# Moving the style images' statistics into the last image of the first attention, in place of a block of their own

## The diff under test

The block with the tag s is gone from `program`. The attention with the tag a gets the style images, and its `timetable` gets new steps for the last image:

- `style_load`, placed 24 slots before the end of the last image: SP issues the four loads at once, into four buffers.
- `style_sum` (four steps, from 10 slots before the end) and `style_mean` (6 slots before the end): DVE sums the images, makes the negative means, and prepares the end part.
- A list of fourteen steps, `STYLE`, placed from 3.6 slots behind the end: shifts (ACT), turns (eight transposes on PE, two copies on ACT), Gram matrices (sixteen instructions on PE, one addition on DVE), and the end part. In the sorted list they stand behind the reciprocal of the last group (3.5) and ahead of the projection of the last image (15.99 and 17.54).

ACT shifts by the column that DVE wrote, so POOL's copy of each mean is gone. PE gets a wait for `style.end_step` ahead of the last projection. The tiles for this are added to `attend`'s, and `cov_style` moves to `program`'s own tiles.

```diff
--- before.py
+++ after.py
@@ -82,6 +82,24 @@
 
 def in_halves(mixed, b, g):
     return mixed and b == 0 and g < 2
+
+
+STYLE = [("style_shift", 0), ("style_shift", 1), ("style_turn", 0), ("style_shift", 2), ("style_turn", 1), ("style_gram", 0), ("style_shift", 3),
+         ("style_turn", 2), ("style_gram", 1), ("style_turn", 3), ("style_gram", 2), ("style_gram", 3), ("style_apart", 0), ("style_end", 0)]
+
+
+class Style:
+
+
+    def __init__(self, sb, sem, x_in, mean, cov):
...
 
 
 def timetable(groups):
@@ -174,6 +192,14 @@
             add(end + when, kind, NB - 1)
         for when, kind in ((0.1, "next_group"), (0.2, "next_factors"), (0.3, "next_z")):
             add(end + place["dsum"] + when, kind, NB - 1)
+    if not mixed:
+        end = NB * size
+        add(end - 24.0, "style_load", NB - 1)
+        for i in range(STYLES):
+            add(end - 10.0 + 0.5 * i, "style_sum", NB - 1, i)
+        add(end - 6.0, "style_mean", NB - 1)
+        for n, (kind, i) in enumerate(STYLE):
+            add(end + 3.6 + 0.05 * n, kind, NB - 1, i)
     return [step for _, _, step in sorted(at)]
 
 
@@ -187,7 +213,7 @@
     return out
 
 
-def attend(nc, tag, groups, shared, W, x_in, xe_in, res_in, out, scratch, scale_s, scale_d, bias, most, final, early=None, nx=None):
+def attend(nc, tag, groups, shared, W, x_in, xe_in, res_in, out, scratch, scale_s, scale_d, bias, most, final, early=None, nx=None, styles=None):
 
 
 
@@ -274,6 +300,9 @@
         by_vector = lambda b, half: b == NB - 1 and half == 1
         sums_in, inverse_ready, inverse_stored = sem("sums_in"), sem("inverse_ready"), sem("inverse_stored")
         wide_ready, norm_done, stored, moved = sem("wide_ready"), sem("norm_done"), sem("stored"), sem("moved")
+        style = None if styles is None else Style(sb, sem, *styles)
+        flipped = [[pairs[p][:, h, :] for h in range(2)] for p in range(2)]
+        gram = [pairs[2][:, p, :] for p in range(2)]
...
@@ -314,6 +343,9 @@
                     for p in range(2):
                         sp.dma_start(nx.ff[p], nx.ff_in[p]).then_inc(nx.ff_loaded[p], 16)
                         sp.dma_start(nx.h[p], nx.h_in[p]).then_inc(nx.h_loaded[p], 16)
+                if kind == "style_load":
+                    for i in range(STYLES):
+                        sp.dma_start(style.x[i][:, :], style.x_in[i]).then_inc(style.loaded[i], 16)
                 if kind == "residual" and res is not None and b < NB:
                     sp.wait_ge(mr_free, mr_n["proj", b - 1, 1])
                     sp.dma_start(res[:, :], res_in[b]).then_inc(res_loaded, 16)
@@ -565,6 +597,37 @@
                         mm = nc.tensor.matmul(po[width * h:width * h + width, :], v, src[:, h, :], start=(kc == 0), stop=(kc == KC - 1),
                                               skip_group_check=True, tile_position=(0, width * h))
                     mm.then_inc(pv_done, 1)
+                if kind == "style_turn":
+                    i = step[2]
+                    if i == 0:
+                        pe.wait_ge(mr_free, mr_n["proj", b, 0] - 1)
+                    pe.wait_ge(style.centred, i + 1)
+                    for half in range(2):
+                        if i > 1:
+                            pe.wait_ge(style.copied, 2 * i + half - 3)
+                        for c in range(4):
+                            at = 512 * half + P * c
+                            mm = nc.tensor.transpose(flipped[i % 2][half][:, P * c:P * c + P], style.xc[i % 2][:, at:at + P], ident)
+                        mm.then_inc(style.turned_ready, 1)
+                if kind == "style_gram":
+                    i = step[2]
+                    if i == 0:
+                        pe.wait_ge(st_free, max(st_n.values()))
+                    pe.wait_ge(style.copied, 2 * i + 2)
+                    if i > 1:
+                        pe.wait_ge(style.added, i - 1)
+                    for c in range(KC):
+                        block_t = style.xt[i % 2][:, c // 4, P * (c % 4):P * (c % 4) + P]
+                        mm = nc.tensor.matmul(gram[i % 2][:, 0:P], block_t, block_t, start=(c == 0), stop=(c == KC - 1))
+                    mm.then_inc(style.gram_ready, 1)
+                if kind == "style_apart":
+                    pe.wait_ge(style.end_step, 4)
+                    pe.wait_ge(style.copied, 2 * STYLES)
+                    nc.tensor.transpose(flipped[0][0][:, 0:P], style.apart[:, :], ident).then_inc(style.end_turned, 1)
+                if kind == "style_end":
+                    pe.wait_ge(style.end_step, 5)
+                    pe.wait_ge(style.added, STYLES)
+                    nc.tensor.matmul(gram[0][:, 0:P], style.apart_t[:, :], style.apart_t[:, :], start=True, stop=True).then_inc(style.end_gram, 1)
                 if kind == "next_linear":
                     pe.wait_ge(st_free, max(st_n.values()))
                     pe.wait_ge(nx.s_ready, 1)
@@ -587,6 +650,8 @@
                                               skip_group_check=True, tile_position=(0, 32 * i))
                     mm.then_inc(mr_full, 1)
                 if kind == "proj":
+                    if style is not None and b == NB - 1:
+                        pe.wait_ge(style.end_step, 5)
                     if nx is not None and b == NB - 1:
                         pe.wait_ge(nx.mr_free, 1)
                     pe.wait_ge(norm_done, n_out * (b + 1))
@@ -632,6 +697,19 @@
                     for h in range(2):
                         act.wait_ge(st_full, n - 1 + h)
                         nc.scalar.activation(e[q % 4][:, 2 * i + h, :], bank_of(n - 1 + h), ACT.Exp).then_inc(st_free, 1)
+                if kind == "style_shift":
+                    i = step[2]
+                    act.wait_ge(style.minus_ready, i + 1)
+                    if i > 1:
+                        act.wait_ge(style.turned_ready, 2 * i - 2)
+                    nc.scalar.activation(style.xc[i % 2][:, :], style.x[i][:, :], ACT.Identity, bias=style.total[:, i:i + 1]).then_inc(style.centred, 1)
+                if kind == "style_turn":
+                    i = step[2]
+                    for half in range(2):
+                        act.wait_ge(style.turned_ready, 2 * i + half + 1)
+                        if i > 1:
+                            act.wait_ge(style.gram_ready, i - 1)
+                        nc.scalar.activation(style.xt[i % 2][:, half, :], flipped[i % 2][half], ACT.Copy).then_inc(style.copied, 1)
                 if kind == "next_silu":
                     act.wait_ge(q_split, 2 * b + 2)
                     act.wait_ge(nx.ff_loaded[0], 16)
@@ -783,6 +861,39 @@
                     else:
                         dve.wait_ge(last_esum, kc)
                         nc.vector.tensor_tensor(dst, src, dst, ALU.add).then_inc(last_esum, 1)
+                if kind == "style_sum":
+                    i = step[2]
+                    dve.wait_ge(style.loaded[i], 16)
+                    nc.vector.tensor_reduce(style.raw[:, i:i + 1], style.x[i][:, :], AX.X, ALU.add).then_inc(style.summed, 1)
+                    dve.wait_ge(style.summed, i + 1)
+                    nc.vector.tensor_scalar(style.total[:, i:i + 1], style.raw[:, i:i + 1], -1.0 / N, None, ALU.mult).then_inc(style.minus_ready, 1)
+                if kind == "style_mean":
+                    dve.wait_ge(style.minus_ready, STYLES)
+                    nc.vector.memset(style.apart[:, :], 0.0).then_inc(style.end_step, 1)
+                    nc.vector.tensor_reduce(style.mean, style.total[:, :], AX.X, ALU.add).then_inc(style.end_step, 1)
+                    dve.wait_ge(style.end_step, 2)
+                    nc.vector.tensor_scalar(style.mean, style.mean, -1.0 / STYLES, None, ALU.mult).then_inc(style.end_step, 1)
+                    dve.wait_ge(style.end_step, 3)
+                    nc.vector.tensor_scalar(style.apart[:, 0:STYLES], style.total[:, :], style.mean, None, ALU.add).then_inc(style.end_step, 1)
+                if kind == "style_gram":
+                    i = step[2]
+                    dve.wait_ge(style.gram_ready, i + 1)
+                    if i == 0:
+                        nc.vector.tensor_copy(style.cov, gram[0][:, 0:P]).then_inc(style.added, 1)
+                    else:
+                        dve.wait_ge(style.added, i)
+                        nc.vector.tensor_tensor(style.cov, gram[i % 2][:, 0:P], style.cov, ALU.add).then_inc(style.added, 1)
+                if kind == "style_apart":
+                    dve.wait_ge(style.end_turned, 1)
+                    nc.vector.tensor_copy(style.apart_t[:, :], flipped[0][0][:, 0:P]).then_inc(style.end_step, 1)
+                if kind == "style_end":
+                    dve.wait_ge(style.end_gram, 1)
+                    dve.wait_ge(style.added, STYLES)
+                    nc.vector.tensor_scalar(style.cov, style.cov, 1.0 / N, None, ALU.mult).then_inc(style.end_step, 1)
+                    dve.wait_ge(style.end_step, 6)
```

(10 more changed lines are left out.)

8 lines of the change are left out of this document (added).

## The computation

```python
def reference(x, ..., L1_conv_s_B, ...):
    x = _L0_conv_ref(x, ...)              # 8-head self-attention per image, projection, x + out
    x = _L1_conv_ref(x, L1_conv_s_B)      # whitening of x, colouring with the style's statistics
    x = _L2_conv_ref(x, ...)              # group norms, gate, three attentions, feed-forward
    x = _L3_conv_ref(x, ...)              # one more attention
```

```python
xf = jnp.transpose(x, (1, 0, 2, 3)).reshape(C, M)
mu = jnp.mean(xf, axis=1, keepdims=True)
xc = xf - mu
cov = jnp.einsum('gim,gjm->gij', xg, xg) / M + eps * jnp.eye(Cg)   # for x and for s_B
```

## Where the time went without the edit

| | us |
|---|---|
| median of 3 runs (lowest, highest) | 4620.9 (4616.62, 4621.9) |
| the profiled execution: device time | 4619.14 |
| the profiled execution: span of its instructions | 4617.3 |
| PE busy (share of the span) | 4120.4 (89%) |
| DVE busy | 3599.5 (78%) |
| ACT busy | 3115.0 (67%) |
| POOL busy | 1517.2 (33%) |
| TensorE clock granted, mean | 0.957 of full speed |

### Profiler output for the unedited kernel

How to read it: one execution, slowest core, us unless ns; L and a number is a source line. 1 busy time by engine, 2 the same in 40 slices (tenths; PEclk the granted TensorE clock), 3 DMA queues, 4 the chain that set the end, 5 groups by cost and what they waited for, 6 DMA issues and landing times. The chain is left out here.

```text
span 4617.3 us, 68678 instructions
## 1 busy us (share of the span) xinstructions
PE 4120.4 (89%) x25550; PEld 1200.9 (26%) x25550; DVE 3599.5 (78%) x4174; ACT 3115.0 (67%) x5561; POOL 1517.2 (33%) x854
## 2 busy tenths in 40 slices
PE   4999999999996775799999999999999999678888
PEld 1222222222221732122222222222222222123333
DVE  7999999999993366787777777787777778377774
ACT  1888888888886454467777777776777777434443
POOL 1111111111110023144433344444433443246666
PEclk6999999999998988799999999999999999779999
DMA  2322322322321244112112122111122110112221
GB/s 60 53 57 60 64 56 62 63 54 62 63 50 40 78 174 151 36 40 50 32 45 50 45 45 50 38 45 42 35 50 48 43 41 18 47 59 70 71 68 56
DMA packets 144281, 261.96 MB, mean 57 GB/s; under 512 B 58192, under 2 KB 58192, under 8 KB 143824
## 3 DMA queue, kind: packets, MB, share of 16 engines
q1 hardware_dynamic: 143952, 257.61, 21.9%
HBM read 155.13 MB, written 85.13 MB: 52 GB/s over the span
## 5 line engine op out<-in xcount | busy, mean ns | idle before, releaser
L755 DVE TENSOR_REDUCE c_mx<-banks 128x2 f32<-128x1024 f32 x1280 | 1524.9, 1220 | 347.2 <-PE banks L516 192.3
L634 ACT ACTIVATE c_e<-banks 128x512 f32<-128x512 f32 x2560 | 1388.0, 595 | 596.2 <-PE banks L550 326.6
L755 DVE TENSOR_REDUCE a_mx<-banks 128x2 f32<-128x1024 f32 x1024 | 1208.8, 1218 | 63.5 <-PE banks L516 53.7
L634 ACT ACTIVATE a_e<-banks 128x512 f32<-128x512 f32 x2048 | 1111.0, 595 | 178.0 <-PE banks L540 155.8
L565 PE MATMUL banks<-c_e,c_vs 128*32 128x512 f32 x4096 | 546.2, 605 | 0.0
L565 PE MATMUL banks<-a_e,a_vs 128*32 128x512 f32 x4096 | 545.5, 605 | 0.2 <-ACT a_e L634 0.2
L461 POOL TENSOR_TENSOR c_esum<-c_e,c_esum 128x1024 f32<-128x1024 f32 x217 | 511.5, 2357 | 35.7 <-ACT c_e L634 11.3
L516 PE MATMUL banks<-a_stack 48*128 48x512 f16 x2048 | 390.8, 390 | 79.7 <-DMA a_stack<-k_halves 26.5
L540 PE MATMUL banks<-a_stack 50*128 50x512 f16 x2048 | 399.5, 387 | 48.7 <-ACT a_e L634 35.3
L540 PE MATMUL banks<-c_stack 50*128 50x512 f16 x2048 | 398.6, 386 | 45.4 <-ACT c_e L634 35.8
L516 PE MATMUL banks<-c_stack 48*128 48x512 f16 x2048 | 377.0, 387 | 23.5 <-DVE c_mx L755 17.0
(11 more groups left out here) (356 smaller groups left out, 4461.2 us busy)
## 6 DMA issues: line engine op xcount, KB each, us to landing
a_stack<-q_halves SPq DMA_DIRECT2D x96, 128.0 KB, 4.3
a_stack<-k_halves SPq DMA_DIRECT2D x96, 128.0 KB, 7.2
c_stack<-q_halves SPq DMA_DIRECT2D x96, 128.0 KB, 4.3
c_stack<-k_halves SPq DMA_DIRECT2D x96, 128.0 KB, 7.0
early_x<-in_x SPq DMA_DIRECT2D x16, 512.0 KB, 9.1
a_res<-in_x SPq DMA_DIRECT2D x16, 512.0 KB, 4.1
q_halves<-a_parts SPq DMA_DIRECT2D x16, 512.0 KB, 3.0
k_halves<-a_parts SPq DMA_DIRECT2D x16, 512.0 KB, 3.8
```

The lines of the kernel that those rows point to most:

```text
L634: nc.scalar.activation(e[q % 4][:, 2 * i + h, :], bank_of(n - 1 + h), ACT.Exp).then_inc(st_free, 1)
L755: nc.vector.tensor_reduce(mx[j % 2][:, :, i, qc, half], slot[:, :, :], AX.X, ALU.max).then_inc(mr_free, 1)
```

## Forecast, written ahead of the run

A chain of transfers to POOL's product was taken to set the attention's end, with the style block serial after it. 4619.14 - 24.23 + 1.4 = 4596.3 profiled, with the median 1.8 above: 4598, range 4591 to 4604.

## On the chip

The kernel now needs 0.53% less time.

The changed kernel runs in 4594.93 us (median of four runs, 4592.48 to 4597.34) against 4619.9 for the kernel before beside it. The ratio is 0.9947, with a 95% interval of 0.9935 to 0.9959: 25 us faster, 19 to 30 with the interval. Forecast were 4598, in a range of 4591 to 4604, and a gain of 22.8 us.

A forecast was written before the change was run, and what follows sets the result against it.

The forecast's parts named there:

- What bounds the stretch: Attention's end: a chain of transfers to POOL's product sets the end, engines mostly idle; the serial style block's 24.23 us goes.
- The handover: Entry of the next block behind the last store: stays 3.69 us from store's issue to first load, costed at no change.
- SP and DVE: SP's four style loads and DVE's sums and means, about 6 us, inside the attention: cost nothing.
- The rival about the loads: Rival, chance 0.03: style loads landing one behind the other delay the last maxima's transfer by 12.8 us, giving 4611.
- The chain on PE: Style transposes and Gram products on PE, 11.0 us, then the end part; projection starts near 1485.4, 2.1 us later than before.
- the warm case: Clock holds through PE's pause of about 1.9 us before the style transposes: attention's last write comes 0.6 us late.
- The price of the fall: Clock falls in PE's pause before the style transposes: sixteen cold transposes cost 1.6 us more, making the delay 2.2 us.
- The forecast of 1.4 in the middle: Delay of the attention's end, taken halfway between clock holding (0.6 us) and falling once (2.2); bounds -1.5 to +3.9.
- Transposes and the clock: PE's style transposes count as busy for the clock, against the Trainium skill; otherwise a delay of 2.2 us rather than 0.6.
- The hidden entry: Rival, chance 0.07: the next block's entry was partly hidden behind the style block and grows by up to 3.7 us: 4602.
- stayed slow through the chain: Rival, chance 0.04: PE at slow clock through the whole style chain and projection, 13.9 us late, so 4610 or so.
- The long statistics block: Rival, chance 0.02: the block after the attention loses its full clock without the style block ahead, adding 44 us: 4642.

The follow-up runs named there:

- loads_late: The change with the four style loads issued directly ahead of the last maxima's small transfers instead of 23 us earlier; median 4613.59 us.
- after_again: The changed kernel run once more with its files unchanged, for a second trace; median 4596.36 us, ratio 0.9951 to the kernel before.
- the repeats: The changed kernel run twice more with its files unchanged; medians 4596.36 and 4596.22 us, ratios 0.9951 and 0.9948 to the kernel before.
- empty block: The change plus one block of a small VectorE write, waits and a clean-up, between attention and long statistics block; median 4596.94 us.
- no_style: The change without the style statistics: the style mean is zero and the covariance the unit matrix; median 4593.68 us.
- inside1: The change with style image 0 handled inside the last group by VectorE and PE, leaving three images behind the evacuation; median 4593.84 us.

## Looking back

### Why the prediction was right, point by point

**What bounds the stretch.** Held. The chain of transfers to POOL's product is unmoved (+9.68 against +9.62), and the block was 24.23 us of serial time, 1.3 of it fixed.

**The handover.** Costed at no change; 3.77 against 3.69 us.

**SP and DVE.** Costed at nothing, and right for the tail: the rows of the maxima are issued 23.6 us behind the style loads, and DVE's sums end at 1440, 32 us ahead of the reciprocal. The rival about the loads was wrong for this place and right as a mechanism: loads_late makes it real, with 6.0 us of wait (0.7 before) and 8.1 in all. Its price was not the 12.8 us for four loads landing one behind the other: in loads_late the loads and the small transfers had all landed 9.1 us after the first issue (1434.70 against 1425.62), and the small ones took 3.6 us longer.

**The chain on PE.** The forecast had the last Gram matrix at 1484.2, which is +13.0; with the clock held DVE began to add it at 1484.45 in after_again, +12.95. The projection came at +13.8 against a forecast +14.2. Two terms were mis-sized. One is the end part: I added 0.3 us for DVE's addition ahead of the turned means, but PE's transpose runs beside it, and from that transpose to the end product it is 0.75 us with the addition in it. The other is the warm projection: its four matmuls took 1.88 us, not twice the 1.13 of the earlier trace rows, so from projection to store's issue it was 2.7 us, not 3.0. Together the warm case is -0.15 us instead of +0.6.

**The clock.** The price of the fall was 1.3 us, not 1.6 (16.52 against 17.80 and 17.87). The sixteen transposes took 3.52 and 3.44 us instead of the forecast 3.67, against 2.04 warm; the rest of the 0.3 was not tried. Both cases occurred: it held once and fell twice in three traces of the change. The forecast of 1.4 in the middle was 0.2 to 0.3 above the cases in which it fell, and that is luck: for a fall the prediction had 2.2, for the clock held 0.6, and both were too high by 0.75 to 1.1 us. The sum by the traces is 24.23 - 0.08 - 1.13 = 23.0 us with the fall and 24.3 with the clock held; the forecast was 22.8. The measured 25 and the repeats (0.9951 and 0.9948, that is 22.6 and 24.0) lie around these. The forecast for the profiled execution, 4596.3, was 3.5 us above its 4592.83; 3.3 of these are the 1.69 ahead of the evacuation and the 1.60 behind the first b_x load.

**Transposes and the clock.** The prediction read from the trace of before that transposes count, as the clock came back at 1502.2, 0.4 us after the sixteen had ended. That reading was too strong, for a row of the timeline that the earlier trace rows leaves out has Gram products running from 1501.56:

```profile
1501.56 2.25 PE L989 MATMUL banks<-s_xt 128*128 128x128 f32 x16
```

The conclusion is borne out by the changed kernel, where the clock was full at 1474.50 and the first Gram product starts at 1474.62.

**The rivals.** The hidden entry would have made the handover up to 3.7 us longer; it was 0.08 longer, and an empty block costs 1.3. PE never stayed slow through the chain: transposes alone brought the clock back after 3.4 us. The long statistics block kept its pace: it ran at the full clock from 1501.8 in the changed kernel, 10.7 us after its first load, as before (1526.0, 10.2 us after), and from that load to its end product it took 61.9 us against 61.6. What I did not have among the rivals is the clock's fall inside the last group, about 7 us. Neither trace of the kernel before shows it, nor does any of the three of the change, nor no_style's. PE's instructions in that group are the same before and after; whether the loads and sums of the change have a part in it is open.

### What to carry to other kernels

Work that depends on nothing belongs where a chain of small transfers leaves the engines idle, and the bound on the gain is read from first issue to first issue of the block, not from its busy time: here 24.2 us of block held 14.0 us of PE, and in the tail all but about 1 us could be hidden. Order decides: the same instructions behind the projection gave back 9 to 10 us, and the same loads 23 us later in the queue 8 in the trace, and more in half of the runs. When the moved work keeps PE busy up to the step that waited, that step runs at the full clock (1.88 us against 3.75 here). And it pays to cut the moved chain to the length of the hole (inside1: the store at +14.91 against +16.52 and +17.80). Whether cutting it further costs anything, these runs don't show.
